# Attention: when ScalarE copies a finished chunk's sums out of PSUM

**Profile.** How to read it: one execution, slowest core, us unless ns; L and a number is a source line. 1 busy time by engine, 2 the same in 40 slices (tenths; PEclk the granted TensorE clock), 3 DMA queues, 4 the chain that set the end, 5 groups by cost and what they waited for, 6 DMA issues and landing times. The chain is left out here.

```text
span 2640.8 us, 45266 instructions
## 1 busy us (share of the span) xinstructions
PE 2264.9 (86%) x13293; PEld 1203.8 (46%) x13293; DVE 1669.6 (63%) x4089; ACT 1360.7 (52%) x2999; POOL 250.9 (10%) x422
## 2 busy tenths in 40 slices
PE   4569999898999968999999999999974788888768
PEld 2235555664665641333333333333343455555545
DVE  5788887635334348888888888889456344463323
ACT  2345555433234320766657666666755455555545
POOL 1011110000000001000000000000034000007201
PEclk7889999999999985999999999999986899999889
DMA  3000000020010123111111101100001000000010
GB/s 105 8 24 17 16 9 9 8 72 21 0 48 25 48 72 79 41 38 26 28 36 28 38 19 34 29 24 2 2 33 33 1 9 9 8 17 26 17 33 9
DMA packets 81981, 72.62 MB, mean 27 GB/s; under 512 B 21222, under 2 KB 79135, under 8 KB 81734
## 3 DMA queue, kind: packets, MB, share of 16 engines
q1 hardware_dynamic: 75782, 65.93, 8.5%
q0 software_dynamic: 3648, 2.15, 0.4%
q10 hardware_dynamic: 2304, 1.58, 0.2%
HBM read 50.05 MB, written 25.79 MB: 29 GB/s over the span
## 5 line engine op out<-in xcount | busy, mean ns | idle before, releaser
L1465 ACT ACTIVATE att_Pr<-att_ST 128x512 f32<-128x512 f32 (+3 forms) x1280 | 587.0, 542 | 282.1 <-ACTq L1464 268.7
L1480 DVE TENSOR_REDUCE att_mx<-att_MX 128x1 f32<-128x512 f32 x768 | 474.4, 682 | 25.7 <-DVEq L1476 24.5
L1350 PE MATMUL att_MX<-att_K,att_Q 48*128 48x512 bf16 (+3 forms) x1280 | 375.2, 362 | 49.3 <-PEq L1349 45.7
L1367 PE MATMUL att_ST<-att_Q,att_K 51*128 51x512 bf16 (+7 forms) x2560 | 396.2, 349 | 12.9 <-PEq L1365 10.9
L1387 PE MATMUL att_OV<-att_Pr,att_Vg 128*32 128x512 f32 (+3 forms) x2560 | 303.9, 547 | 0.1
L1481 DVE CUSTOM_DVE_ANT_0 att_MX<-att_MX,att_above 128x384 f32<-128x384 f32 (+3 forms) x512 | 238.2, 520 | 60.8 <-DVEq L1476 53.6
L1350 PEld LDWEIGHTS att_MX<-att_K,att_Q 48*128 48x128 bf16 x1280 | 99.7, 94 | 366.7 <-issue 345.8
L1367 PEld LDWEIGHTS att_ST<-att_Q,att_K 51*128 51x128 bf16 (+1 forms) x2560 | 149.9, 94 | 107.2 <-issue 54.6
L509 PE MATMUL mix_pF<-mix_xm,cmw_Wfk 128*128 128x512 f32 x256 | 121.0, 624 | 20.1 <-DVE mix_xm L744 10.2
L954 PE MATMUL fq_pF<-fq_fT,fq_w1T 128*128 128x512 f32 x256 | 112.3, 593 | 3.1 <-issue 1.6
L527 PE MATMUL mix_pO<-cmw_Wfv,mix_kf 128*128 128x256 f32 x512 | 112.1, 380 | 2.5 <-ACT mix_sg L580 2.5
(11 more groups left out here) (342 smaller groups left out, 3542.8 us busy)
## 6 DMA issues: line engine op xcount, KB each, us to landing
qk_pieces<-fq_piece SPq DMA_DIRECT2D x48, 256.0 KB, 3.0
att_Q<-qk_pieces SPq DMA_DIRECT2D x384, 32.0 KB, 1.8
att_K<-qk_pieces SPq DMA_DIRECT2D x336, 32.0 KB, 1.8
mix_xin<-in_x SPq DMA_DIRECT2D x8, 512.0 KB, 3.8
mix_xres<-in_x SPq DMA_DIRECT2D x8, 512.0 KB
out<-x SPq DMA_DIRECT2D x8, 512.0 KB, 2.9
hT<-in_w SPq DMA_DIRECT2D x2, 1024.0 KB, 7.5
mod_wmod<-in_L_wmod SPq DMA_DIRECT2D x1, 1536.0 KB
```

The source lines that it names most:

```text
L1350: pe.matmul(MX[:, u[0] % 3, 0:cols], Q[k, 0, mxg[1], c, p, rr * P:(rr + 1) * P], K[k, 0, mxg[1], w, p, 0:cols], start=True, stop=True).the ...
L1367: mm = pe.matmul(ST[:, 2 * p + half, r0:], K[k, part, eg[1], n // CT, p, n % CT * P:(n % CT + 1) * P], Q[k, part, eg[1], c, p, r0:], start ...
L1465: act.activation(Pr[:, e % 2, 2 * half + p, r0:], ST[:, 2 * p + half, r0:], ACT.Exp).then_inc(p_ready, 1)
L1480: return dve.tensor_reduce(best, part, AX.X, ALU.max)
```

**Timings so far.**

| | before |
|---|---|
| time, median of 3 runs | 2641.72 us (2639.54 to 2643.72) |
| the profiled execution's own time | 2642.56 us |
| its span in the trace | 2640.8 us |
| TensorE matmuls busy | 2264.9 us (86%) |
| VectorE busy | 1669.6 us (63%) |
| ScalarE busy | 1360.7 us (52%) |
| ScalarE exponentials, L1465 | 1280, 587.0 us busy, 282.1 us idle before them |
| ScalarE copy of the sums, L1452 | 32, median 618 ns |

**Computes.**

```python
def _L1_attn_ref(x, wq, bq, wk, bk, wv, bv, wo, bo):
    ...
    q = proj(wq, bq)
    k = proj(wk, bk)
    v = proj(wv, bv)
    scale = 1.0 / np.sqrt(HD).astype(np.float32)
    scores = jnp.einsum('bhqd,bhkd->bhqk', q, k) * scale
    mask = jnp.triu(jnp.full((t, t), NEG, jnp.float32), k=1)
    attn = jax.nn.softmax(scores + mask, axis=-1)
    out = jnp.einsum('bhqk,bhkd->bhqd', attn, v)
    out = out.transpose(0, 2, 1, 3).reshape(b, t, d)
    return out @ wo + bo
```

**Modification.** The copy was called behind the third exponential of a new chunk's first step (the second pair goes through `half` 1 and then 0, so the pair `(1, 1)` comes third). It is now called in that chunk's second step, between its first pair of exponentials and its second. The very first chunk still has no copy ahead of it, and the last chunk's copy behind the loops stays.

```diff
             for e, (c, n) in enumerate(ESTEPS):
                 r0 = (n - CT * c) * P if n >= CT * c else 0
                 for p in range(2):
+                    if p == 1 and e == HEADS_AT[c] + 1 and not (first and e == 1):
+                        act_out(act, (c + 1) % NC)
                     for half in HALVES[p]:
                         act.wait_ge(st_done, 1)
                         act.sem_inc(st_done, -1)
                         act.activation(Pr[:, e % 2, 2 * half + p, r0:], ST[:, 2 * p + half, r0:], ACT.Exp).then_inc(p_ready, 1)
-                        if e == HEADS_AT[c] and (p, half) == (1, 1) and not (first and e == 0):
-                            act_out(act, (c + 1) % NC)
```

**Forecast.** Chunk heads were taken as bound by a chain through three engines; P·V starting 0.7 us later on the mean over 31 heads gives 22 us, removed wait already counted: 2641.7 + 22 = 2663; predicted 2662 us, between 2651 and 2670.

**Outcome.** The kernel now needs 0.86% more time.

| | before | after |
|---|---|---|
| time, median of 4 runs | 2641.27 us (2639.54 to 2643.72) | 2663.88 us (2662.07 to 2666.60) |
| span of the profiled execution | 2640.8 us | 2661.9 us |
| ScalarE busy | 1360.7 us | 1363.2 us |

The changed kernel is slower: 1.0086 times the time of before, 95% interval 1.0068 to 1.0103, which is 22.6 us. No engine got more work. The time lies inside attention: from the first P·V matmul to the last it took 876.7 us before (1052.9 to 1929.6 us) and 897.4 us after (1050.8 to 1948.2 us), 20.7 us of the 21.1 us between the two spans.

What follows compares the result with a forecast made beforehand.

Steps and rivals of the forecast that it cites:

- The wait that goes: At chunk heads, TensorE's next score matmuls stop waiting for the fourth exponential: 10.7 us removed over 31 heads.
- The wait that comes: At chunk heads, P·V waits for the copy behind six exponentials: 0.8 us later, 0.7 us mean, 22 us over 31.
- Passed on whole: Behind P·V at the heads, VectorE already waits (0.82 us idle), so the 0.8 us delay is not absorbed.
- The strongest way to the other side: Around most heads VectorE's maxima set the pace, hiding P·V's wait: only 10.7 us gained, about 2631 us; faster, chance 0.05.

**Why the prediction was right.**

**The cause.** The changed kernel is 22.6 us slower because at 31 chunk heads (a head is the first step of a new chunk of queries) TensorE's P·V matmuls now wait for ScalarE's copy of the finished sums. The copy had been done long before they wanted it; now it stands behind six exponentials, and TensorE stood idle 29.4 us for it (0.1 us before). Moving the copy alone to other places in ScalarE's order moved the time with it: 12.7 us faster than before behind the fourth exponential, 2.4 us more behind the fifth, 78.7 us more behind the eighth. With only the signals moved that let the next loads begin, the time stayed at 2639.95 us against 2639.89.

**The wait that goes.** The prediction said that the score matmuls' wait for the delayed fourth exponential would go, and priced it at 10.7 us. The wait fell from 10.7 to 2.2 us, so it went for the most part and not whole. Its worth was more than its row: with the copy behind the fourth exponential, where that wait goes and no P·V wait comes, the kernel was 12.7 us faster (its row fell to 2.3 us as well). So this term was undersized. In that kernel the attention stretch lost 13.6 us, of which 9.5 are idle time of TensorE and 4.1 are busy time of its matmuls. The busy time of the score matmuls, 396.2 us before, was 391.0 us there, 389.4 with the copy behind the fifth and 389.2 in the changed kernel, but 395.7 with only the signals moved, where the wait stays. The likely reading is that a pipelined matmul that overlaps the wait carries a part of it as busy time; no experiment tested that by itself. Since the prediction never subtracted the row, but counted from where P·V starts, its sum was not touched.

**The wait that comes.** It said that P·V would start 0.8 us later at the head it read, and 0.7 us on the mean of all heads. At that head the start moved by 0.72 us, a little less. Counted from the head's first exponential, the next two exponentials began at 2.24 us, where the prediction had 2.23. But the copy began at 3.21 us, where the prediction had 3.28, since it started 0.12 us before the listed end of the exponential ahead of it (1358.74 against 1358.86), and it took 0.60 us in place of 0.62. The hand-over to TensorE, 0.15 us in the prediction, measured 0.15 us (copy's end at 1359.34, P·V at 1359.49). The attention stretch grew by 20.7 us, which over 31 heads is 0.67 us. The mean of 0.7 us was set by judgement from the chunks' widths and the old waits, so that it came so close is in part luck.

**Passed on whole.** It said that VectorE was already waiting for what follows, so that nothing would take up the delay. VectorE's wait for the transposes grew at that head from 0.82 to 1.54 us, the same 0.72, and over the kernel from 62.6 to 86.4 us. With the copy two exponentials later still, the time grew by more than the delay (78.7 us, where 31 heads times 1.70 us are 53), so nothing was seen to be taken up there either.

**The strongest way to the other side** was that VectorE's maxima set the pace around the heads and hide the delay, with only the gain left, at 2631 us. The traces show the opposite: VectorE's own wait grew with the delay. The gain by itself exists, though: a copy one exponential later than before, not three, has it, at 2627.19 us.

**What the prediction left out** is TensorE's clock. It stayed small here. At three heads of the changed kernel the P·V matmuls took 1.93 or 1.94 us in place of 1.07, with the granted clock at half. All three had waited 1.04 us, but so had six others at which P·V took 1.06 or 1.07 us at the full clock. The lines are from the timeline of the changed kernel (two heads) and from its windows around the first of them (the last three columns: granted clock, DMA share, GB/s):

```profile
1206.08 0.37 PE L1350 MATMUL att_MX<-att_K,att_Q 48*128 48x512 bf16 x1
1207.49 1.93 PE L1387 MATMUL att_OV<-att_Pr,att_Vg 128*32 128x512 f32 x8 [1.04 <-PEq L1384]
...
1321.93 1.06 PE L1387 MATMUL att_OV<-att_Pr,att_Vg 128*32 128x512 f32 x8 [1.04 <-PEq L1384]
```

```profile
1205.00:1207.00 2.00, 1.45 (x11) 0.63 (x10) 2.00 (x7) 1.71 (x4) 0.00 (x0) 1.00 0.01 2
1207.00:1209.00 2.00, 1.51 (x8) 0.23 (x8) 1.05 (x5) 1.32 (x3) 0.36 (x2) 0.63 0.22 65
1209.00:1211.00 2.00, 2.00 (x14) 0.95 (x10) 0.26 (x1) 0.00 (x0) 0.47 (x3) 0.52 0.26 58
1211.00:1213.00 2.00, 1.34 (x14) 0.56 (x14) 1.52 (x10) 1.25 (x3) 0.00 (x0) 1.00 0.19 54
```

The mean granted clock of the attention stretch was 0.99 before and after, so this is a small part of the 22.6 us. Summed over windows of one microsecond, the clock stood at half for 20.2 us of the stretch before and 23.5 us after. With matmuls that take 1.93 us there in place of 1.07, the 3.3 us more are worth some 1.5 us, an estimate from these rows; it was not measured by itself.

**What to carry to other kernels.**

When a copy frees a buffer that another engine writes next, list what that engine needs on either side of it: here the next scores need the exponentials, and P·V needs the copy. The best of the five places tried is behind the last piece of work that is needed earlier and ahead of the first that is needed later. One place too early cost 12.7 us here, two too late 35.3 us (22.6 + 12.7).

To price such a move, follow the engine that waits and count when its next instruction can start, from the timeline; do not only add up the rows of idle time. Here they gave 20.9 us for the change (measured in attention 20.7), but 6.5 us with the copy behind the fifth exponential (measured 1.6) and a gain of 8.4 us behind the fourth (measured 13.6). And ask of each new idle time on TensorE whether it may cost the clock as well: with waits of 1.6 to 2.0 us at the heads the kernel lost 78.7 us, where the later starts of P·V account for 53, and the clock stood at half behind more than half of these waits.

**What the runs showed of the hardware.**

TensorE's clock fell at some gaps of one to two microseconds inside a stretch that was otherwise busy. With the copy behind the eighth exponential, at one head with a wait of 1.97 us, the granted clock fell to 0.50 (1.2 GHz) and stayed there until some 9 us after the matmuls began again. The length of the gap alone did not decide it. Of nine heads of the changed kernel that waited 1.04 us, P·V ran at half clock at three. Of nine heads that waited 2.02 us with the copy behind the eighth exponential, P·V ran at half clock at one and took 1.06 or 1.07 us at the other eight, though at four of these the clock fell within 3 us of P·V's start. The Trainium skill, "TensorE: Matmul & The Clock Gate", section "What's actually happening", says that a monitor sets the clock by how busy the engine has been of late, with two levels, 1.2 and 2.4 GHz. On the two levels the trace agrees: the windows of the kernel before, shown below, have 1.00 and 0.50.

Price of this: with the copy behind the eighth exponential the attention stretch (1050.7 to 2009.1) was 81.7 us longer than before. Its row (length in us, busy us and number of TensorE's matmuls first, granted clock third from the end):

```profile
1050.70:2009.10 958.40, 873.46 (x7465) 337.37 (x7467) 706.51 (x1882) 596.50 (x1305) 34.18 (x148) 0.93 0.10 24
```

TensorE stood idle 84.9 us in it, against 40.8 before, 44.1 more. That is about the new wait at P·V of 58.2 us, less 8.5 us of the score matmuls' wait (L1365) and 5.3 us of the maxima matmuls' (L1349). The other 37.6 us are busy time: 873.5 against 835.9 us, for 7465 matmuls against 7466, with a mean clock of 0.93 in place of 0.99. In windows of one microsecond the clock stood at half for about 126 us, against 20 before. So longer matmuls at half clock are the likely reading of nearly all of the 37.6 us, but no experiment changed the clock by itself.

In the kernel before, too, the same fall is seen at a turn of the loop over groups: TensorE waits 2.70 us at L1349 (the wait ahead of the maxima matmuls), and the P·V matmuls behind take 1.93 us. The windows around it have the granted clock third from the end.

```profile
1321.41 0.36 PE L1350 MATMUL att_MX<-att_K,att_Q 48*128 48x128 bf16 x2 [2.70 <-PEq L1349]
...
1323.68 1.93 PE L1387 MATMUL att_OV<-att_Pr,att_Vg 128*32 128x512 f32 x8
```

```profile
1319.00:1321.40 2.40, 0.00 (x0) 0.02 (x1) 0.73 (x5) 0.00 (x0) 0.63 (x3) 1.00 0.17 43
1321.40:1323.40 2.00, 1.91 (x11) 0.71 (x11) 0.41 (x3) 0.98 (x2) 0.00 (x0) 0.73 0.27 63
1323.40:1325.40 2.00, 1.91 (x9) 0.30 (x9) 0.80 (x6) 1.12 (x3) 0.00 (x0) 0.50 0.20 48
```
